# Splitting the experts' weights six pieces on GpSimd and two on VectorE, with ScalarE decoding and scaling the rows

## The edit

In the experts, GpSimd makes the remainders of pieces 0 to 5 and VectorE those of 6 and 7, after its splits of the hidden rows and of the next slot's x; ScalarE rounds one piece of the next slot's weights behind each GELU. Decoding the fields and scaling the output rows move from VectorE to ScalarE (owner is stored negated, a match is `Relu(1 - Abs(first - owner))`). GpSimd converts the token. Empty rows get their dummy token when the slot rows are filled in the first attention stage, by 34 transfers of another layout in place of 26. Loads of biases are parted. In attention of layer 1 `count_fails` goes behind the last `turn` and one `values`, and the failure test is a `tensor_scalar` in place of a `scalar_tensor_tensor`.

```diff
-    FILLS = 26
-    fill = SLOT_ROWS * ROW // P // FILLS
-    zeros = big[5][:, 5184:5184 + fill]
+    FILL = 4 * SQ
+    FILLS = SLOT_ROWS // P // FILL
+    blank = big[5][:, 5184:5184 + FILL * ROW].rearrange("p (r c) -> p r c", c=ROW)
...
-                sp.dma_start(x_slots.rearrange("(p r) c -> p (r c)", p=P)[:, fill * f:fill * f + fill], zeros).then_inc(filled, 16)
+                sp.dma_start(x_slots.rearrange("(r p) c -> p r c", p=P)[:, FILL * f:FILL * f + FILL, :], blank).then_inc(filled, 16)
...
                 for c in range(LAG, CH):
                     values(n, c - LAG)
-                    if c == CH - 1 and next_turns:
-                        if prev is not None and (not isinstance(prev, int) or prev > 0):
-                            pe.wait_ge(place_step, prev * PLACE_STEPS + (2 - PLACE_STEPS))
-                        count_fails(n + 1, 1 - b)
                     turn(n, b, c)
                 values(n, LAG)
+                if next_turns:
+                    if prev is not None and (not isinstance(prev, int) or prev > 0):
+                        pe.wait_ge(place_step, prev * PLACE_STEPS + (2 - PLACE_STEPS))
+                    count_fails(n + 1, 1 - b)
                 values(n, LAG + 1)
...
-                nc.vector.scalar_tensor_tensor(out=fail[b], in0=eighth, scalar=left, in1=top[b][:, TOPK - 1:TOPK],
-                                               op0=ALU.max, op1=ALU.is_ge).then_inc(fail_ready, 1)
+                nc.vector.tensor_scalar(fail[b], eighth, left, top[b][:, TOPK - 1:TOPK],
+                                        op0=ALU.max, op1=ALU.is_ge).then_inc(fail_ready, 1)
...
-    DVE_PIECE = HALF - 1
-    POOL_W1, POOL_W2 = range(DVE_PIECE), range(HALF, PIECES)
-    POOL_PIECES = PIECES - 1
+    DVE_PIECES = 2
+    POOL_PIECES = PIECES - DVE_PIECES
...
         def _(pool):
-            with pool.Fori(0, PAIRS - 2) as r:
+            with pool.Fori(0, PAIRS - 1) as r:
                 for b in range(2):
-                    second_parts(r * 2 + (b + 3), 1 - b, POOL_W2)
+                    second_parts(r * 2 + (b + 3), 1 - b)
                     add_rows(r * 2 + (b + 1), 1 - b)
-                    second_parts(r * 2 + (b + 4), b, POOL_W1)
...
             def up(s, b):
-                pe.wait_ge(w_split, s * POOL_PIECES + HALF)
-                pe.wait_ge(w_split_dve, s + 1)
+                pe.wait_ge(w_split, by_pool(s, HALF))
...
             def down(s, b):
-                pe.wait_ge(w_split, s * POOL_PIECES + PIECES)
+                pe.wait_ge(w_split, by_pool(s, POOL_PIECES))
+                pe.wait_ge(w_split_dve, s * DVE_PIECES + 1)
...
         def _(act):
+            def decode(s, at, b, loads):
+                act.wait_ge(x_loaded[b], 16 * loads)
+                act.wait_ge(token_ready, s + 1)
+                first, diff, second, tok = (xr[b][:, :, a] for a in (R_FIRST, R_DIFF, R_SECOND, R_TOK))
+                ch = Chain(act, decode_step, s * DECODE_STEPS)
+                ch.step(nc.scalar.activation(dist, first, ACT.Abs, bias=owner[:, at]))
+                ch.link(nc.scalar.activation(tokenf[b], tok, ACT.Copy))
+                ch.link(nc.scalar.activation(same, dist, ACT.Relu, bias=cst[:, C_ALL:C_ALL + 1], scale=-1.0))
+                for t in range(SQ):
+                    nc.scalar.activation(share[b][:, t:t + 1], same[:, t:t + 1], ACT.Identity, bias=second[:, t:t + 1],
+                                         scale=diff[:, t:t + 1]).then_inc(decoded, 1)
+
+            def scale_o(s, b):
+                act.wait_ge(decoded, s * SQ + SQ)
+                act.wait_ge(o_copied, s + 2)
+                for t in range(SQ):
+                    nc.scalar.activation(yr[b][:, t, :], yr[b][:, t, :], ACT.Copy, scale=share[b][:, t:t + 1]).then_inc(o_scaled, 1)
+
+            def slot(s, at, b, loads, next_loads):
                 for h in range(HC):
                     gelu(s, b, h, loads)
-                    if w2_next is not None and h % 2:
-                        first_part(s + 1, 1 - b, HALF + h // 2, w2_next)
-                if w1_next is not None:
-                    for n in range(HALF):
-                        first_part(s + 2, b, n, w1_next)
+                    if next_loads is not None:
+                        first_part(s + 1, 1 - b, h, next_loads)
+                if not isinstance(s, int) or s > 0:
+                    scale_o(s - 1, 1 - b)
+                decode(s, at, b, loads)
...
         def _(dve):
-            def second_part(s, b):
-                raw, hi, lo = weight_part(e_parts[b], DVE_PIECE)
-                dve.wait_ge(w_hi_ready, s * PIECES + (DVE_PIECE + 1))
-                nc.vector.tensor_tensor(out=lo, in0=raw, in1=hi.bitcast(F32), op=ALU.subtract).then_inc(w_split_dve, 1)
+            def second_parts(s, b):
+                for n in range(POOL_PIECES, PIECES):
+                    raw, hi, lo = weight_part(e_parts[b], n)
+                    dve.wait_ge(w_hi_ready, s * PIECES + (n + 1))
+                    nc.vector.tensor_tensor(out=lo, in0=raw, in1=hi.bitcast(F32), op=ALU.subtract).then_inc(w_split_dve, 1)
...
-                decode(s, at, b)
-                dve.wait_ge(o_copied, s + 2)
-                for t in range(SQ):
-                    nc.vector.tensor_scalar(yr[b][:, t, :], yr[b][:, t, :], share[b][:, t:t + 1], None, op0=ALU.mult).then_inc(o_scaled, 1)
+
+            def slot(s, b, loads_before, more=True):
+                copy_o(s - 1, 1 - b, loads_before)
+                split_h(s)
+                if more:
+                    split_x(s + 1)
+                    second_parts(s + 1, 1 - b)
```

More of the change, by code:

```diff
@@ L358, in attention_0 @@
     PS_O, PS_D = 6, 7
-    FILLS = 26
-    fill = SLOT_ROWS * ROW // P // FILLS
-    zeros = big[5][:, 5184:5184 + fill]
-    assert 5184 + fill <= 8192 and fill * FILLS * P == SLOT_ROWS * ROW
+    FILL = 4 * SQ
+    FILLS = SLOT_ROWS // P // FILL
+    blank = big[5][:, 5184:5184 + FILL * ROW].rearrange("p (r c) -> p r c", c=ROW)
+    assert 5184 + FILL * ROW <= 8192 and FILL * FILLS * P == SLOT_ROWS
     def by_pe(g):
@@ L406, in attention_0 @@
     heads_loaded = [sem("heads_loaded_even"), sem("heads_loaded_odd")]
-    vh_ready, zeros_ready, filled = sem("vh_ready"), sem("zeros_ready"), sem("filled")
+    vh_ready, blank_ready, filled = sem("vh_ready"), sem("blank_ready"), sem("filled")
     s_ready, exp_done, pv_done, sum_done = sem("s_ready"), sem("exp_done"), sem("pv_done"), sem("sum_done")
@@ L425, in _ @@
                 load(hb, bass.ds(hb * D, D))
-            sp.wait_ge(zeros_ready, 1)
+            sp.wait_ge(blank_ready, 2)
             for f in range(FILLS):
-                sp.dma_start(x_slots.rearrange("(p r) c -> p (r c)", p=P)[:, fill * f:fill * f + fill], zeros).then_inc(filled, 16)
-            sp.dma_start(out[S:S + SLOT, :].rearrange("(t p) c -> p t c", p=P),
-                         zeros[:, 0:SQ * C].rearrange("p (t c) -> p t c", c=C)).then_inc(filled, 16)
+                sp.dma_start(x_slots.rearrange("(r p) c -> p r c", p=P)[:, FILL * f:FILL * f + FILL, :], blank).then_inc(filled, 16)
+            sp.dma_start(out[S:S + SLOT, :].rearrange("(t p) c -> p t c", p=P), blank[:, 0:SQ, 0:C]).then_inc(filled, 16)
             sp.wait_ge(filled, 16 * FILLS + 16)
@@ L445, in _ @@
                 load(hb, bass.ds(hb, 1), bass.ds(hb * D, D))
-            nc.gpsimd.memset(zeros, 0.0).then_inc(zeros_ready, 1)
+            nc.gpsimd.memset(blank, 0.0).then_inc(blank_ready, 1)
+            pool.wait_ge(blank_ready, 1)
+            nc.gpsimd.tensor_copy(blank.rearrange("p (r t) c -> p r t c", t=SQ)[:, :, :, R_TOK],
+                                  cst[:, C_DUMMY:C_DUMMY + SQ].unsqueeze(1).to_broadcast([P, FILL // SQ, SQ])).then_inc(blank_ready, 1)
             def rows(n, hp, hb, half):
@@ L1500, in _ @@
             ch.link(nc.vector.scalar_tensor_tensor(out=basef, in0=owner[:, :], scalar=float(S), in1=before, op0=ALU.mult, op1=ALU.add))
+            ch.step(nc.vector.tensor_scalar(owner[:, :], owner[:, :], -1.0, None, op0=ALU.mult))
             ch.link(nc.vector.tensor_copy(slot_base[:, :], basef))
@@ L1516, in experts @@
     b1_t = [small[:, HC * b:HC * b + HC] for b in range(2)]
+    share = [small[:, 16 + SQ * b:16 + SQ * b + SQ] for b in range(2)]
+    tokenf = [small[:, 24 + SQ * b:24 + SQ * b + SQ] for b in range(2)]
+    token = small[:, 32:32 + SQ].bitcast(U32)
+    dist, same = small[:, 40:40 + SQ], small[:, 44:44 + SQ]
     b2_t = [small[:, 64 + C * b:64 + C * b + C] for b in range(2)]
-    share = [small[:, 16 + SQ * b:16 + SQ * b + SQ] for b in range(2)]
-    token = [small[:, 24 + SQ * b:24 + SQ * b + SQ].bitcast(U32) for b in range(2)]
-    tokenf, dummy = small[:, 32:32 + SQ], small[:, 40:40 + SQ]
     xr = [big[4][:, 4096 + 1024 * b:4096 + 1024 * b + SQ * ROW].rearrange("p (t c) -> p t c", c=ROW) for b in range(2)]
@@ L1527, in experts @@
     HALF = PIECES // 2
-    DVE_PIECE = HALF - 1
-    POOL_W1, POOL_W2 = range(DVE_PIECE), range(HALF, PIECES)
```

(137 more changed lines are left out.)

## The program it belongs to

```python
def _L1_ffn_ref(x, Wg, bg, W1, b1, W2, b2):          # 8 experts, top 2 of each token
    gate_logits = xf @ Wg + bg
    top_w, top_i = jax.lax.top_k(gate_logits, TOP_K)
    top_w = jax.nn.softmax(top_w, axis=-1)
    w_dense = jnp.sum(jax.nn.one_hot(top_i, E) * top_w[..., None], axis=1)
    for e in range(E):
        h = jax.nn.gelu(xf @ W1[e] + b1[e], approximate=False)   # 256 -> 1024
        out = out + w_dense[:, e:e + 1] * (h @ W2[e] + b2[e])    # 1024 -> 256
...
t = t + _L1_attn_ref(_ln_t(t), ...)                  # scores, top 32 of 4096, softmax, values
t = t + _L1_ffn_ref(_ln_t(t), ...)
```

## The kernel as it stood

| | us |
|---|---|
| median of 3 runs | 3305.13 (3303.26 to 3307.56) |
| the profiled execution's own time | 3305.91 |
| its span in the profile | 3304.1 |
| busy PE / DVE / ACT / POOL | 2874.8 / 2530.1 / 2108.3 / 987.7 |

### Its profile

The page is one execution under the profiler, slowest core; times in us unless marked ns, Lnnn a source line. Parts: engine busy times, 40 slices in busy tenths (PEclk is TensorE's granted clock), DMA queues, the critical chain, the costliest instruction groups (busy, mean ns, idle before and its releaser), DMA issues. The chain is left out here.

```text
span 3304.1 us, 58037 instructions
## 1 busy us (share of the span) xinstructions
PE 2874.8 (87%) x18114; PEld 1754.1 (53%) x18114; DVE 2530.1 (77%) x5059; ACT 2108.3 (64%) x2910; POOL 987.7 (30%) x873
## 2 busy tenths in 40 slices
PE   6889999999999999888999999999994776677776
PEld 2412222222222222255888888888884776667766
DVE  7668888888888888657777777777764778888786
ACT  1289988999899998610677777777763333334333
POOL 2200000000000000000444444554444666556655
PEclk9999999999999999999999999999997888888888
DMA  2292100101010100130000000000012554455553
GB/s 106 66 377 112 26 14 15 26 1 27 2 26 1 26 1 1 42 124 12 12 25 21 25 23 23 23 25 25 25 47 98 138 135 134 134 138 139 149 141 83
DMA packets 137687, 212.16 MB, mean 64 GB/s; under 512 B 15744, under 2 KB 118528, under 8 KB 132096
## 3 DMA queue, kind: packets, MB, share of 16 engines
q1 hardware_dynamic: 122944, 190.32, 18.0%
q0 software_dynamic: 14528, 19.40, 3.5%
HBM read 133.49 MB, written 76.19 MB: 63 GB/s over the span
## 5 line engine op out<-in xcount | busy, mean ns | idle before, releaser
L487 ACT ACTIVATE big<-ps,big 128x1024 f32<-128x1024 f32 x1024 | 1068.1, 1127 | 112.6 <-PE ps L585 110.7
L585 PE MATMUL ps<-big 128*128 128x512 f16 x2048 | 557.2, 383 | 17.7 <-DMA big<-qk_scr 13.0
L598 PE MATMUL ps<-big 128*32 128x512 f32 x4096 | 545.3, 604 | 20.3 <-ACT big L475 20.3
L542 DVE TENSOR_TENSOR big<-big 128x1024 f32<-128x1024 f32 x320 | 393.0, 1228 | 192.0 <-ACT big L487 171.1
L585 PEld LDWEIGHTS ps<-big 128*128 128x128 f16 x2048 | 146.6, 97 | 654.7 <-ACT big L487 428.1
L1026 POOL TENSOR_TENSOR w_parts<-extra,w_parts 128x512 fp32r<-128x512 f32 x256 | 343.2, 1346 | 440.8 <-ACT w_parts L1216 437.8
L1599 POOL TENSOR_TENSOR e_parts<-big,e_parts 128x512 fp32r<-128x512 f32 x266 | 355.8, 1672 | 298.1 <-ACT e_parts L1699 298.1
L544 DVE TENSOR_TENSOR big<-big 128x1024 f32<-128x1024 f32 x320 | 397.0, 1241 | 11.0
L1636 PE MATMUL ps<-x_parts,e_parts 128*128 128x256 f32 x624 | 216.0, 346 | 216.4 <-DVE h_parts L1747 214.7
L1705 ACT ACTIVATE ps<-ps,big 128x256 f32<-128x256 f32 x312 | 139.2, 447 | 398.6 <-PE ps L1638 392.8
L451 POOL COPY big<-big 128x512 f32 (+1 forms) x16 | 9.9, 616 | 1202.7 <-DVE big L525 1202.7
(11 more groups left out here) (200 smaller groups left out, 6109.1 us busy)
## 6 DMA issues: line engine op xcount, KB each, us to landing
big<-w_in SPq DMA_DIRECT2D x78, 1024.0 KB, 7.3
x_slots<-big SPq DMA_DIRECT2D x26, 1360.0 KB, 35.5
big<-qk_scr SPq DMA_DIRECT2D x64, 256.0 KB, 6.5
big<-x_slots SPq DMA_DIRECT2D x39, 260.0 KB, 2.7
qk_scr<-big SPq DMA_DIRECT2D x64, 128.0 KB, 1.9
big<-b_in SPq DMA_DIRECT2D x39, 128.0 KB, 2.3
big<-x_in SPq DMA_DIRECT2D x8, 512.0 KB, 7.9
big<-xT_in SPq DMA_DIRECT2D x4, 1024.0 KB, 10.2
```

The costliest lines, as they stand in the source:

```text
L487: nc.scalar.activation(probs[:, g % RING_P, 2 * (u % 2):2 * (u % 2) + 2, :], ps[:, at:at + 2, :], ACT.Exp, bias=bound[hb]).then_inc(exp_do ...
L542: nc.vector.tensor_tensor(out=tmp[g % 2], in0=a, in1=b, op=ALU.add).then_inc(sum_done, 1)
L585: last = nc.tensor.matmul(ps[:, at + a, :], kst[hb][:, P * k:P * k + P], qst[hb][:, 2048 * half + 512 * (u // (2 * GROUPS)):][:, 0:512], s ...
L598: last = nc.tensor.matmul(ps[32 * j:32 * j + 32, PS_O, :], vh[hb][:, 4 * r + j, :], probs[:, g % RING_P, j, :], start=(r == 0), stop=(r == ...
```

## Expected

The prediction took the 39 successive expert slots to set the end, with GpSimd or TensorE bounding each slot after the change: 3305 - 217 (experts) - 25 (attention) = 3063, say 3065 us, range 3015 to 3130.

## Measured

Faster: a run takes 8.8% less time than it did.

| | before | after |
|---|---|---|
| median | 3305.08 us (3303.26 to 3307.56, 4 runs) | 3014.47 us (3011.36 to 3016.3, 4 runs) |
| ratio to before | | 0.9119, 95% interval 0.9103 to 0.9135 |
| span of the profiled execution | 3304.1 us | 3014.2 us |
| first score matmul of layer 1's attention | 1551.4 us | 1553.3 us |
| first `up` matmul of the experts | 2529.7 us | 2518.1 us |

The account below looks back on a forecast made before the run.

Parts of the forecast that it names:

- VectorE was locked out, not overloaded: Experts: VectorE's two-SBUF-operand weight piece lasts 7.93 us beside GpSimd's run; TensorE idles 186.1 us, 5.6 us a slot.
- the parts of the change work together: Experts: small SBUF operations to ScalarE, weight pieces behind VectorE's splits, GpSimd paced by ScalarE; together 217 us over 38 slots.
- VectorE's pieces would come where GpSimd has nearly finished: Experts: VectorE's weight pieces go behind its hidden and x splits, where GpSimd has nearly finished; no separate size given.
- The slower case that the prediction named: Experts: VectorE's two pieces still locked out, two long waits, some 2.3 us a slot more, near 3365 us; slower 0.05.
- the size of a slot: Experts: GpSimd or TensorE sets about 14.4 us a slot, 5.7 us less than before; 217 us over 38 slots.
- they would no longer run slower after the idle stretch: Experts: TensorE's matmuls no longer run slower after the long idle stretch; expected without a size.
- The prediction's sum for GpSimd: Experts: GpSimd needs 6 x 1.690 + 2 x 1.592 = 13.3 us a slot.
- The attention term: Attention over tokens: most of TensorE's 41.6 us wait for the failure count's input hidden one chunk later, about 25 us.
- The finer fill of the slot rows: Beside the first attention: the finer fill should cost nothing.

## Looking back

### Why the prediction had the cause right and the gain too small

**What set the time.** The gain of 291 us is for the most part the end of a lock-out in the experts: one engine, VectorE, held until another, GpSimd, is through. Before, in 36 of the 39 slots, GpSimd's unbroken run of weight pieces held up one VectorE instruction that reads two SBUF operands, for five to eight microseconds, and the hidden rows' split that TensorE's `up` was waiting for stood behind it in VectorE's queue. The direct proof: with GpSimd's pieces cut from 512 to 8 columns and VectorE's instructions unchanged, VectorE's piece took 0.69 us in the steady slots instead of up to 8.03, and the kernel 3062.21 us (one run) instead of 3306.56. That took the experts from 774.4 to 527.9 us; the change left 496.1.

**That VectorE was locked out, not overloaded: right.** With the change's order of weights but decoding and scaling back on VectorE the kernel took 3005.52 us: all that work fits, VectorE busy 88% of a stretch of 300 us, with TensorE at 100%. The Trainium skill says who contends, in "SBUF — State Buffer", section "Who interferes with whom": a VectorE instruction with two SBUF inputs contends with a GpSimd instruction that reads SBUF; of VectorE's two-port modes it says that whichever issues first gets the shared pair of ports for the whole instruction. The traces agree on who contends: the splits of the hidden rows, with one operand in PSUM, kept 0.42 us beside GpSimd's run. On how long they show both: in the steady slots VectorE waited for a whole run of five or six GpSimd instructions, in the first slot and in attention for one of them.

**That the parts of the change work together, decoding off VectorE and pieces behind the splits: the prediction took it so, and the runs showed that either part is enough.** Giving only the weight piece to GpSimd made the kernel slower, 3329.63 us: decoding became the victim, 6.5 us in place of 0.2. But moving only decoding and scaling to ScalarE gave 3059.07 us, and only the new order of the weights, with the attention edits, 3005.52 us. Each half by itself takes the lock-out off TensorE's path, so their gains do not add. The moves to ScalarE bring nothing on top of the order: the kernel without them is at least as fast (0.9089 of before, interval 0.9072 to 0.9106, against 0.9119, interval 0.9103 to 0.9135). By the traces its slots are shorter: nothing holds GpSimd's conversion of the token, 0.24 us in place of 1.18, and GpSimd's cycle is 12.1 us in place of 12.36. Why the run leaves VectorE's way when only decoding moves is read from the timeline, where GpSimd's run lies beside the PSUM splits and VectorE's piece waits for weights that land late; what fixes that place was not tested by itself.

**That VectorE's pieces would come where GpSimd has nearly finished, and that nothing would take the lock-out's place: right in the main, off by 0.36 us a slot.** After the change VectorE's two pieces come 3.0 us before GpSimd's run ends and take 4.2 us in a slot, where they take 1.3 us behind the run. The slower case that the prediction named, the pieces locked out, came about for the first of the two, but mostly while TensorE was in the down-projection. The small rest that reaches TensorE, with GpSimd's own cycle, makes the steady slot 12.36 us, where TensorE by itself ran 12.0.

**The step that failed: the size of a slot, 14.4 us forecast, 12.4 us in the steady stretch (12.7 with the ends).** The prediction took the old slot of 20.1 us less TensorE's idle time in it, 5.6 us (written as 5.7 in its sum), and so kept the old rate of the matmuls: that they would no longer run slower after the idle stretch was named and given no price. Before, after each such wait some twenty matmuls followed each other at 0.213 us instead of 0.120 (from starts at 2910.98, 2911.19, 2911.40 against 2915.10, 2915.22, 2915.34). That is 20 x 0.093 = 1.9 us a slot, about 70 us in 38 slots, and the experts' gain was 61 us above the forecast. The granted clock says the same: after 6.3 us of idle time it was 0.50 in the slow stretch, the level of 1.2 GHz, and then 1.00, that of 2.4 GHz (before; the columns are us, PE busy and records, PEld, DVE, ACT, POOL, granted clock, DMA share, GB/s):

```profile
2910.70:2914.70 4.00, 4.00 (x19) 4.00 (x20) 3.49 (x10) 1.44 (x3) 0.07 (x1) 0.50 0.52 132
2915.00:2920.00 5.00, 5.00 (x45) 5.00 (x44) 2.92 (x6) 3.17 (x7) 3.77 (x3) 1.00 1.03 377
```

The idle time of 5.6 us and this 1.9 us make 7.5 us, and that is what a slot lost: from start to start it took 19.9 us on average before, the first slot left out, and 12.4 in the steady stretch after. Over 100 us of the experts the granted clock was 0.85 before and 1.00 after:

```profile
2940.00:3040.00 100.00, 71.80 (x508) 70.79 (x508) 79.37 (x135) 39.94 (x82) 60.76 (x47) 0.85 0.52 141
```

```profile
2700.00:2800.00 100.00, 100.00 (x812) 98.35 (x811) 97.50 (x171) 74.80 (x189) 91.15 (x75) 1.00 0.78 224
```

The prediction's sum for GpSimd, 6 x 1.690 + 2 x 1.592 = 13.3 us, lay below 14.4 and so did not set the forecast, but its parts were wrong too. The 1.69 us were the mean recorded span of a piece; in a run the pieces start 1.25 us apart, and six of them take 7.5 us to the next instruction's start. The Trainium skill warns of that in "Perfetto Trace Analysis", section "GPSIMD Engine Instruction": time GpSimd by the spacing of its starts, not by the reported span. This trace agrees, with 1.83 us of mean span after the change beside a spacing of 1.25. On the other side the sum left out the conversion of the token, 2.0 us with the wait behind it; the two adds take 2.9 us. Together that is the measured cycle of 12.35 us, just above TensorE's own work.

**The attention term: forecast 25 us, measured 12 us.** The two edits by themselves took the kernel from 3304.09 to 3291.93 us. The prediction took 25 of the 41.6 us that TensorE waits for the failure count's input as gain. That input is the failure test, one column on VectorE, which had been held by GpSimd as well: a median of 1.09 us before, 0.27 after. In the kernel after the change TensorE's wait for it fell from 41.6 to 7.6 us, as expected, but TensorE's wait for the normalised row grew from 3.5 to 26.9 us: 34.0 - 23.4 = 10.6 us are left. VectorE's later work was no earlier (in three tiles read, the row was ready 9.5 to 9.9 us after the failure test began before, and 9.7 us after it with the edits), and TensorE met it at the next place. The two errors have opposite signs (61 us too little in the experts, 13 too much here), and the measured 3014.47 us lies half a microsecond under the forecast's range. The finer fill of the slot rows, forecast to cost nothing, cannot be told from the spread: layer 1's attention began 1.9 us later after the change, and 0.3 us later with the rows' work back on VectorE, where the fill is the same.

### What to carry to other kernels

Look for an instruction of VectorE that is far longer than its shape and ends when a run of GpSimd ends; then ask what stands behind it in VectorE's queue. Moving that one instruction away may only pass the wait on to the next one with two SBUF operands; place such instructions where nothing behind them is awaited, or after GpSimd's run. Add up GpSimd's cycle from the starts of its instructions, the small ones too. And when an idle stretch of TensorE goes, count the slow matmuls that followed it as well as the stretch itself.

### What the runs showed of the hardware that was not expected

- In the steady slots a whole run of GpSimd instructions is one lock-out: a VectorE instruction over 128 x 2 elements took a median of 6.50 us beside runs of six pieces (about 8.0 us). In these runs each record overlaps the next by some 0.6 us (1.88 us long, 1.25 us apart).
- In the first slot before the change the records of a run of twelve overlap by only 0.05 us (1.3 us long), and there VectorE got in between: a held instruction ended with one GpSimd instruction, not with the run. What makes the records overlap was not tested. VectorE's conversion of 128 x 2 elements (1.13 us in place of 0.17) and its two scalings (2.70 in place of 0.61), with one tensor in SBUF each, were held there too:

```profile
2537.66 15.97 POOL L1599 TENSOR_TENSOR e_parts<-big,e_parts 128x512 fp32r<-128x512 f32 x12 [27.40 <-ACT e_parts L1699]
...
2544.42 1.82 DVE L1753 TENSOR_TENSOR e_parts<-big,e_parts 128x512 fp32r<-128x512 f32 x1 [1.14 <-ACT e_parts L1699]
...
2548.76 1.13 DVE L1766 CAST big<-big 128x2 uint32<-128x2 f32 x1
2549.81 2.70 DVE L1779 TENSOR_SCALAR big<-big 128x256 f32<-128x256 f32 x2
```

- A VectorE piece that begins, by the records, 0.60 us before GpSimd's run (2900.04 against 2900.64) is held as well, for 7.93 us; one that begins 0.76 us before it (2961.22 against 2961.98), and so ends before the run begins, is through in 0.69 us.
- The hold works both ways: GpSimd's conversion of 128 x 2 elements took 1.18 us while VectorE's two pieces were getting through, and 0.24 us where they came after it.
